# Moving three of sixteen state inputs from VectorE to GpSimd in a selective scan

**Profiler page.** How to read it: one execution, slowest core, us unless ns; L and a number is a source line. 1 busy time by engine, 2 the same in 40 slices (tenths; PEclk the granted TensorE clock), 3 DMA queues, 4 the chain that set the end, 5 groups by cost and what they waited for, 6 DMA issues and landing times. The chain is left out here.

```text
span 2429.4 us, 35682 instructions
## 1 busy us (share of the span) xinstructions
PE 2176.5 (90%) x11932; PEld 1652.7 (68%) x11932; DVE 1724.6 (71%) x3391; ACT 1156.1 (48%) x2266; POOL 1169.5 (48%) x1035
## 2 busy tenths in 40 slices
PE   7999789999999999999969998998887989877898
PEld 5777668888888888888857786686333334323587
DVE  6454367777676777777665543877888999899776
ACT  4333255565555556555543332422574656644431
POOL 2122355666565656666322222341377776767242
PEclk9999989999999999999989999999898989989899
DMA  3000100000000000000020000001000000000101
GB/s 109 1 1 1 53 10 1 4 12 10 1 9 8 10 1 1 1 1 1 1 74 1 1 1 16 27 14 30 1 1 0 1 0 1 1 0 0 35 21 35
DMA packets 26169, 30.04 MB, mean 12 GB/s; under 512 B 5745, under 2 KB 23409, under 8 KB 25986
## 3 DMA queue, kind: packets, MB, share of 16 engines
q1 hardware_dynamic: 25986, 27.73, 3.6%
HBM read 25.63 MB, written 2.10 MB: 11 GB/s over the span
## 5 line engine op out<-in xcount | busy, mean ns | idle before, releaser
L2121 POOL TENSOR_TENSOR mamba_state_times_C<-mamba_state,mamba_C_on_all 128x512 f32<-128x512 f32 x256 | 340.7, 1352 | 162.3 <-DVE mamba_state L2585 114.9
L1554 POOL TENSOR_SCALAR attn_prob<-attn_prob,attn_inv_row_sum,attn_step_gate 128x256 f32<-128x256 f32 (+7 forms) x256 | 211.7, 828 | 252.7 <-DVE attn_inv_row_sum L1869 250.6
L103 POOL TENSOR_TENSOR gffn_hiddenT_lo<-gffn_gate_up,gffn_hiddenT_hi 128x512 fp32r<-128x512 f32 x88 | 114.4, 1300 | 402.5 <-ACT gffn_hiddenT_hi L790 402.0
L1780 ACT CAST attn_probT_hi<-banks 128x512 fp32r<-128x512 f32 (+3 forms) x384 | 172.3, 484 | 234.8 <-PE banks L1668 234.8
L2194 PE MATMUL banks<-mamba_state_times_C,all_ident 128*128 128x512 f32 x512 | 273.8, 636 | 7.0 <-POOL mamba_state_times_C L2121 5.6
L103 DVE TENSOR_TENSOR attn_probT_lo<-banks,attn_probT_hi 128x512 fp32r<-128x512 f32 (+3 forms) x384 | 200.1, 549 | 59.3 <-ACT attn_probT_hi L1780 58.2
L1862 DVE TENSOR_REDUCE attn_row_max<-banks 128x1 f32<-128x256 f32 (+7 forms) x256 | 192.1, 751 | 65.4 <-PE banks L1659 62.5
L1772 ACT ACTIVATE attn_prob<-banks,attn_minus_max 128x256 f32<-128x256 f32 (+7 forms) x256 | 192.6, 752 | 38.9 <-DVE attn_minus_max L1864 38.7
L2413 ACT ACTIVATE banks<-mamba_delta,mamba_A 128x512 f32<-128x512 f32 x244 | 168.2, 691 | 66.6 <-DVE mamba_state L2585 64.9
L107 PE MATMUL banks<-attn_probT_hi,attn_v_hi 128*128 128x256 f32 (+1 forms) x640 | 184.8, 289 | 15.5 <-DVE attn_probT_lo L103 15.5
L1668 PE MATMUL banks<-all_ident,attn_prob 128*128 128x128 f32 x1152 | 173.3, 278 | 17.6 <-DVE attn_probT_lo L103 17.6
(11 more groups left out here) (405 smaller groups left out, 6556.4 us busy)
## 6 DMA issues: line engine op xcount, KB each, us to landing
rffn_w<-in_f_w SPq DMA_DIRECT2D x16, 256.0 KB, 2.8
gffn_raw_w<-in_f_gate_proj_w SPq DMA_DIRECT2D x2, 1408.0 KB, 6.7
gffn_raw_w<-in_f_up_proj_w SPq DMA_DIRECT2D x2, 1408.0 KB, 9.6
gffn_raw_w<-in_f_down_proj_w SPq DMA_DIRECT2D x2, 1408.0 KB, 7.1
all_x<-in_x SPq DMA_DIRECT2D x4, 512.0 KB, 11.4
attn_wq<-in_at_wq SPq DMA_DIRECT2D x4, 512.0 KB, 4.0
attn_wo<-in_at_wo SPq DMA_DIRECT2D x4, 512.0 KB, 3.9
rffn_w<-in_f_w SPq DMA_DIRECT2D x16, 128.0 KB, 2.7
```

Source lines behind the costliest of these rows:

```text
L103: return eng.tensor_tensor(lo, value, hi.bitcast(F32), ALU.subtract)
L1554: pl.tensor_scalar(pr, pr, rden[:, n:n + 1], step_gate[:, b, i, h:h + 1], ALU.mult, ALU.mult).then_inc(s_sp, 1)
L1780: act.copy(pT.hi[:, lo:lo + width, i % TB * P:(i % TB + 1) * P], turn[part % 2][:, 0:width * P].rearrange("p (j q) -> p j q", j=width)).th ...
L2121: pl.tensor_tensor(hc[:, g % HCR, :], h[:, g % HR, :], call[:, g // C % 2, :], ALU.mult).then_inc(s_hc, 1)
```

**Timings so far.**

- measured, median of 3 runs: 2436.32 us
- the profiled execution's own time: 2431.15 us
- its span in the profile: 2429.4 us
- scans of the Mamba stage: 1729 to 2244 us of the span
- busy over the whole span: TensorE 2176.5 us, VectorE 1724.6 us, ScalarE 1156.1 us, GpSimd 1169.5 us
- granted TensorE clock over the span: 0.958

**Task.**

```
x, z  = split(in_proj(hidden))                    # 512 channels each
x     = silu(conv1d(x, 4 taps, causal) + conv_b)
dt_lo, B, C = x_proj(x)                           # 16 + 16 + 16 numbers per token
delta = softplus(dt_proj(dt_lo) + dt_bias)
A     = -exp(A_log)                               # 512 x 16
# scan over the tokens t, for every channel and each of 16 states n:
h[t,n] = h[t-1,n] * exp(delta[t] * A[n]) + delta[t] * x[t] * B[t,n]
y[t]   = sum over n of h[t,n] * C[t,n]  + D * x[t]
out    = out_proj(y * silu(z))
```

**Patch.** For states 4, 8 and 12 of each chunk the state's input is made by GpSimd in four instructions, one for each tile, spread over the scans 10, 7, 5 and 3 before the state's first scan. They write a buffer of their own, and read B from a copy in SBUF, which ScalarE makes of `bankBC`; the matmul for it comes three states early. VectorE leaves `state_inputs` out for these states, and its scans read the other buffer. TensorE's matmul for C of these states waits for ScalarE's last copy, not for VectorE's input. The matmul that sums a product comes three scans later in TensorE's order instead of two. To make room in SBUF, `e` (exp of minus abs) now lies in the buffer of the padded x, with waits that keep the two uses apart.

```diff
-        e = pool.sb("exp_minus_abs", [P, C, BLK])
+        e = xpad[:, :, HIST:]
...
+        ball = pool.sb("B_on_all", [P, BLK])
+        other_inp = pool.sb("state_input_by_pool", [P, C, BLK])
...
+        POOL_STATES = (4, 8, 12)
+        POOL_INPUTS = {n * C - 10: (n, 0) for n in POOL_STATES}
+        POOL_INPUTS.update({n * C - 7: (n, 1) for n in POOL_STATES})
+        POOL_INPUTS.update({n * C - 5: (n, 2) for n in POOL_STATES})
+        POOL_INPUTS.update({n * C - 3: (n, 3) for n in POOL_STATES})
+        B_LEAD, Y_LAG = 3, 3
+
+        def pool_steps(step):
+            return step // S * len(POOL_STATES) + sum(n < step % S for n in POOL_STATES)
+
+        def dve_steps(step):
+            return step - pool_steps(step)
...            # GpSimd, ahead of the product of scan j
+                    if j in POOL_INPUTS:
+                        n, c = POOL_INPUTS[j]
+                        mine = pool_steps(ch * S + n)
+                        if c == 0:
+                            pl.wait_ge(s_Bs, mine + 1)
+                            pl.wait_ge(s_dx, 2 * ch + 2)
+                        pl.tensor_tensor(other_inp[:, c, :], dx[:, ch % 2, c, :], ball[:, :], ALU.mult).then_inc(s_di, 1)
...            # TensorE
+                    if n + B_LEAD - 1 in POOL_STATES:
+                        pe.wait_ge(s_Bs, pool_steps(step + B_LEAD - 1) + 1)
                     pe.matmul(bankBC[:, :], pick[:, n:n + 1]...).then_inc(s_B, 1)
+                def b_for_pool(step):
+                    pe.wait_ge(s_Cs, step - B_LEAD + 1)
+                    pe.matmul(bankBC[:, :], pick[:, step % S:step % S + 1]...,
+                              bc3[:, step // S % 2, :], start=True, stop=True).then_inc(s_Bo, 1)
                 def c_on_all(step):
-                    pe.wait_ge(s_db, step + 1)
+                    if step % S in POOL_STATES:
+                        pe.wait_ge(s_Cs, step)
+                    else:
+                        pe.wait_ge(s_db, dve_steps(step) + 1)
...
-                        if j % C == 0 and j:
-                            b_on_all(step + 1) if step % S < S - 1 or ch < CHS - 1 else None
+                        if j % C == 0 and step % S + B_LEAD in POOL_STATES:
+                            b_for_pool(step + B_LEAD)
+                        if j % C == 0 and j and (step + 1) % S not in POOL_STATES and step + 1 < CHS * S:
+                            b_on_all(step + 1)
...
-                        if g >= 2:
-                            ysum(g - 2)
+                        if g >= Y_LAG:
+                            ysum(g - Y_LAG)
...            # ScalarE
+                def b_to_sbuf(step):
+                    act.wait_ge(s_Bo, pool_steps(step) + 1)
+                    if pool_steps(step):
+                        act.wait_ge(s_di, pool_steps(step) * C)
+                    act.copy(ball[:, :], bankBC[:, :]).then_inc(s_Bs, 1)
...
+                    if j % C == 0 and j // C + B_LEAD in POOL_STATES:
+                        b_to_sbuf(g // C + B_LEAD)
...            # VectorE
-                    if c == 0:
-                        dve.wait_ge(s_db, step + 1)
+                    if step % S in POOL_STATES:
+                        dve.wait_ge(s_di, pool_steps(step) * C + c + 1)
+                    elif c == 0:
+                        dve.wait_ge(s_db, dve_steps(step) + 1)
...
+                    fresh = other_inp[:, c, :] if step % S in POOL_STATES else inp[:, step % 2, c, :]
...
-                    if j % C == 2 and j < U - 2:
+                    if j % C == 2 and j < U - 2 and j // C + 1 not in POOL_STATES:
                         state_inputs(g // C + 1)
```

More of the change, by code:

```diff
@@ L2008, in mamba @@
         s_B, s_C, s_Cs = pool.sem("B_on_all"), pool.sem("C_on_all"), pool.sem("C_in_sbuf")
+        s_Bo, s_Bs, s_di = pool.sem("B_for_pool"), pool.sem("B_in_sbuf"), pool.sem("input_by_pool")
         s_db, s_dA, s_h = pool.sem("input_ready"), pool.sem("decay_ready"), pool.sem("state_ready")
@@ L2173, in b_on_all @@
                         pe.wait_ge(s_Cs, step)
+                    if n + B_LEAD - 1 in POOL_STATES:
+                        pe.wait_ge(s_Bs, pool_steps(step + B_LEAD - 1) + 1)
                     pe.matmul(bankBC[:, :], pick[:, n:n + 1].broadcast_to([6 * S, P]), bc3[:, ch % 2, :], start=True, stop=True).then_inc(s_B, 1)
+                def b_for_pool(step):
+                    pe.wait_ge(s_Cs, step - B_LEAD + 1)
+                    pe.matmul(bankBC[:, :], pick[:, step % S:step % S + 1].broadcast_to([6 * S, P]),
+                              bc3[:, step // S % 2, :], start=True, stop=True).then_inc(s_Bo, 1)
                 def c_on_all(step):
-                    pe.wait_ge(s_db, step + 1)
+                    if step % S in POOL_STATES:
+                        pe.wait_ge(s_Cs, step)
+                    else:
+                        pe.wait_ge(s_db, dve_steps(step) + 1)
                     pe.matmul(bankBC[:, :], pick[:, step % S + S:step % S + S + 1].broadcast_to([6 * S, P]),
@@ L2300, in _ @@
                         job(ch, j)
-                        if g >= 2:
-                            ysum(g - 2)
-                ysum(CHS * U - 2)
-                ysum(CHS * U - 1)
+                        if g >= Y_LAG:
+                            ysum(g - Y_LAG)
+                for g in range(CHS * U - Y_LAG, CHS * U):
+                    ysum(g)
                 pe.wait_ge(s_ys, CHS * C)
@@ L2320, in take_x @@
                         act.wait_ge(s_hi, k + 1)
+                        if k:
+                            act.wait_ge(s_q, k * C)
                     act.copy(xpad[:, c, HIST:], bank[:, :]).then_inc(s_xe, 1)
@@ L2372, in take_abs @@
                         act.wait_ge(s_q, k * C)
+                    if c == 0 and k + 1 < CHS:
+                        act.wait_ge(s_hi, k + 2)
                     if k >= 2 and c == 0:
-                        act.wait_ge(s_db, (k - 1) * S)
+                        act.wait_ge(s_db, dve_steps((k - 1) * S))
+                        act.wait_ge(s_di, pool_steps((k - 1) * S) * C)
                     act.activation(e[:, c, :], bank[:, :], ACT.Abs).then_inc(s_ab, 1)
@@ L2437, in _ @@
                 act.preload_act_table_set("natural_log_exp_and_others")
+                keep_history(0)
                 for c in range(2):
@@ L2459, in _ @@
                     take_z(0, c, bankY[c - 1])
-                keep_history(0)
                 for n in range(2, NBLK):
@@ L2566, in state_inputs @@
                     ch = step // S
-                    dve.wait_ge(s_B, step + 1)
+                    dve.wait_ge(s_B, dve_steps(step) + 1)
                     if step % S == 0:
@@ L2584, in scan @@
                     first = last[:, c, j // C:j // C + 1] if ch % NCH else 0.0
-                    dve.tensor_tensor_scan(h[:, g % HR, :], decay_bank(g)[:, :], inp[:, step % 2, c, :], first,
+                    fresh = other_inp[:, c, :] if step % S in POOL_STATES else inp[:, step % 2, c, :]
+                    dve.tensor_tensor_scan(h[:, g % HR, :], decay_bank(g)[:, :], fresh, first,
                                            ALU.mult, ALU.add).then_inc(s_h, 1)
```

**Effect.** Slower: a run takes 0.60% more time than it did.

The changed kernel takes 2449.68 us (median of 6 runs, 2446.96 to 2458.62) against 2435.39 us before (6 runs, 2432.05 to 2442.42). The ratio is 1.0060, with a 95% interval of 1.0043 to 1.0076: slower by 0.6%, where 2419 us were forecast. The profiled executions differ by 2445.2 - 2429.4 = 15.8 us. GpSimd's first and last product with C start 512.7 us apart before (1730.8 and 2243.5) and 524.0 us apart after (1733.8 and 2257.8), so 11.3 us of it lie within the scans. The profiled execution of before (2431.15 us) was one of its quick ones, so single traces here are good to a few us only.

The account below looks back on a forecast made before the run. The prediction took VectorE to pace the scans, TensorE second, with a 27.1 us ceiling. It summed 3 x 4.5 + 5.5 = 19 us, less about 1.5 us, to 17.5 us saved: 2419 us, range 2408 to 2433 us.

Parts of the forecast that it names:

- The gain that was forecast: Scan stage: 19 us saved over four chunks, less about 1.5 us for copies and waits, so 17.5 us.
- VectorE sets the pace, so two thirds of its saving stay even in the first three chunks: First three scan chunks: VectorE paces, TensorE is second limit; 4.5 of 6.8 us saved in each.
- The last chunk keeps nearly all of its 6.8 us: Last scan chunk, TensorE busy only 93.12 us: 5.5 us of VectorE's saving should remain.
- GpSimd can carry it: States 1 to 12: GpSimd's 25.4 us per four states fit VectorE's 26.6 us, so few waits; 61 us added in all.
- The rival that was priced at 2460 us: GpSimd's inputs collide with VectorE's accesses, take 2.35 us each, VectorE waits; slower by over 0.5% had chance 0.09.
- 1.5 us for the extra copies of B and the waits around them: Scan stage: ScalarE's extra copies and the new waits around them cost about 1.5 us of the 19 us.
- A later sum lets TensorE run past late products: TensorE in the first three chunks: the later sum lets it pass late products, supporting the 4.5 us each; no separate size.
- TensorE's 62.8 us of waiting for VectorE's input falls away for three states in sixteen: TensorE's idle time in the scans: of 62.8 us waiting for VectorE's input, three states in sixteen lose the wait.

**Why the prediction was wrong.**

**The main cause.** The gain that was forecast does not exist, because in the first three of the four chunks of scans TensorE is a second limit beside VectorE, and the change leaves TensorE's work as it was. With VectorE's twelve inputs left out and nothing put in their place the kernel took 2434.30 us, against 2434.50 us before, and VectorE's waits before its scans grew by 21 us (36.7 to 58.1 us). With some 50 us of TensorE's matmuls taken out of the stage the same omission was worth 14.3 us (2428.46 to 2414.19 us; about 7 us either way), and those waits grew by only 7.6 us. On top of a gain of nothing came the price of the new exchange: putting back just the twelve early matmuls of B and ScalarE's copies of them made it 2443.36 us, 9.1 us more.

**VectorE sets the pace, so two thirds of its saving stay even in the first three chunks.** This step failed. It was read from busy shares: VectorE was busy for 118 of 131 us. TensorE was busy 113 to 118 us of the same 131 us. The prediction called it the second limit and still credited 4.5 of 6.8 us a chunk; no row gave these two thirds. The two engines take turns: TensorE's program is in order, with the matmul for C behind the next chunk's projections, convolution and earlier sums; ScalarE's is in order too, with decays behind the copy of C; and a scan needs its decay. A VectorE that arrives earlier waits there. At the first state fed by GpSimd it stood idle for 3.24 us, where before it had made an input for 2.26 us and then idled 0.98 us before the same scan: all of the saved time came back. Over all scans its idle time went from 37 to 68 us. The credit of 4.5 us for each of these chunks measured nothing: with the inputs left out for free they took 132.9, 136.8 and 136.1 us in one trace (from a copy of C by ScalarE to the same copy of the next chunk), against 132.7, 136.7 and 133.3 us before.

**The last chunk keeps nearly all of its 6.8 us.** The mechanism was right. TensorE has no next chunk to prepare there. Leaving the inputs out for free shortened that chunk by 4.9 us against the kernel before (98.8 to 93.9 us) and by 7.3 us against the kernel that only moved `e` (101.2 us), where 5.5 us were written. The real change kept 2.1 us (96.7 us).

**GpSimd can carry it.** Right, in rate and in price. Its 48 inputs took 1.27 us each, 61 us, and VectorE waited 0.4 us for them. Cutting them to 16 of 512 columns left the time at 2448.82 us. The rival that was priced at 2460 us, collisions that slow these instructions to 2.35 us, did not come: the slowest took 1.287 us. That rival's sum was also wrong in itself: its 93 us hold 48 of a chunk's 64 products and were set against the 87 us of all 64; with all of them, 64 x 1.35 + 12 x 2.35 = 115 us. The time did end on the slower side, but by another way.

**1.5 us for the extra copies of B and the waits around them.** This term was mis-sized; it measured 9.1 us. (In that pair of kernels TensorE's twelve early matmuls, 5.1 us, come back too. The kernel before has them as well, at a later place, so a part of the 9.1 us may be theirs.) The copies are only 7.0 us of an engine that is busy under two thirds of the time, but they stand in two in-order programs and use the one bank that B and C share. With them, ScalarE waited 13.1 us for TensorE, TensorE 9.8 us for the copies, and VectorE's wait for decays rose from 42.5 to 60.2 us.

**A later sum lets TensorE run past late products.** It did: where this was the only difference, the wait of its weight loads for GpSimd's products fell from 36.3 to 16.3 us. But the sign of what it is worth was wrong. TensorE waited longer for VectorE's inputs instead (65.0 to 82.8 us), and GpSimd longer for TensorE. Four product buffers mean that GpSimd's product g needs the sum of product g - 4, and a sum placed one scan later comes behind one scan's more of TensorE's other work. GpSimd's wait for the sums rose from 15.4 to 81.4 us, and the time from 2441.79 to 2445.55 us. In the full change the wait is 55.0 us, and the kernel with GpSimd's inputs but the old place of the sum stands at a ratio of 1.0037, the full change at 1.0060. The intervals of these ratios overlap, so that the waits are shown and the price of some 4 to 6 us is likely but not settled.

**TensorE's 62.8 us of waiting for VectorE's input falls away for three states in sixteen.** Only in small part. With GpSimd's inputs and the sum at its old place the wait was 57.5 us in 30 waits, against 65.0 us in 39 in the kernel that only moved `e`: 7.5 us less, where three sixteenths are 12 us. The later sum put it up again, to 69.3 us in the full change. And TensorE's work stayed the same, so what it waited less here bought no time.

**What was not priced.** The kernel with only `e` moved into the padded x buffer stood at a ratio of 1.0019 (1.0002 to 1.0036), 3.7 us, of which its trace shows nothing in the scans. Whether this is real and where it lies stays open. Nor was the clock priced, and some of the slower kernels had a slightly lower granted clock. With the copies back it was 0.9515 in the median against 0.9535 without them, and at the slope that the runs of the kernel before show (an estimate from 28 runs, 1.8 us for 0.001) 3 to 4 of the 9.1 us go with it. Whether the new order lowers the clock or the clock fell by chance stays open. The clock is not the whole price: the kernel with GpSimd's inputs, the copies of B and the old place of the sum had 0.9545 in the median, against 0.954 before, and still took 2445.60 us against 2438.05 us.

The steps add up to the 14.3 us measured, with the last as what is left over: about 0 for the work taken off VectorE (the moved `e` included), 8 to 9 us for the exchange of B, nothing for GpSimd's work, and the rest, some 5 us, for the later sum. Taken alone the later sum measured 3.8 us. Each of these prices is uncertain by several us.

**What to carry to other kernels.**

Two engines at 90% and 86% of a stage, as here, can both be limits: before pricing an offload, leave the work out with nothing in its place, as the upper bound of what the offload can give. When work moves to another engine, price the hand-over (the bank, the copy, and its place in each in-order program) apart from the work; here the work was free and the hand-over cost some 9 us. A consumer that is placed later in an in-order program with the same number of buffers ahead of it makes its producer wait (15.4 to 81.4 us here). Whether one more buffer cures that was not tried.

The Trainium skill, in "Perfetto Trace Analysis", section "Optimizing Scalar/DVE Operations", says that offloading from a saturated VectorE to GpSimd may make sense, but might not help since the two share an SBUF read port. Here it did not help, as the rule warns, but for another reason than the port: GpSimd's 48 instructions ran at 1.27 us and added nothing.

**What the hardware showed that was not expected.**

Twelve scans (three in each chunk) take their decay from SBUF and not from a PSUM bank, so both their inputs lie in SBUF. Their durations spread from 1.21 to 2.31 us (ns, minimum, median, maximum, for the six of them in the first and third chunk; before, then after):

```profile
L2585 DVE TENSOR_TENSOR_SCAN mamba_state<-mamba_decay_ahead,mamba_state_input x6: 1209/1256/2223, 1789.6 to 2064.6; 128x512 f32<-128x512 f32 x6
```

```profile
L2637 DVE TENSOR_TENSOR_SCAN mamba_state<-mamba_decay_ahead,amba_state_input_by_pool x6: 1210/2224/2309, 1794.8 to 2080.8; 128x512 f32<-128x512 f32 x6
```

Scans with their decay in a bank stay within 1.19 to 1.29 us in both kernels. After the change the two groups of six averaged 1.92 and 1.93 us in place of 1.57 and 1.61 us, 12 scans x 0.34 us = 4 us of VectorE's time given back. This is not only GpSimd's added work: with its inputs cut to 16 columns they still averaged 1.74 us, and with the later sum alone, and no inputs on GpSimd, 1.76 and 1.66 us. What counts is when GpSimd's instructions fall beside them. The Trainium skill, "SBUF — State Buffer", section "Who interferes with whom", says that a VectorE instruction with two SBUF inputs contends with a GpSimd instruction that reads SBUF, and one with at most one SBUF input, outside the two-port modes, does not. The traces agree: the slow ones (2.2 us) are found only among the scans with both inputs in SBUF, and GpSimd's products, which read SBUF, run beside them (its slowest took 2.28 us). As GpSimd's load made no difference to the time, this was not what decided.

The granted TensorE clock was 0.94 over the scans before and 0.93 after, with dips to its lower level of 1.2 GHz at different places: 0.54 from 1950 to 1960 us before, 0.50 from 1820 to 1830 us after, where TensorE was busy for the whole 10 us. They add to the scatter of single chunks, which is why the verdicts above go by the timed ratios. The trace with the copies put back had such a stretch in chunk 1 (0.50 from 1800 to 1810 us) and in chunk 3 (0.51 from 2100 to 2110 us). The time of a run goes with its mean granted clock: of 28 runs of the kernel before, the one at 0.961 took 2424.18 us and the one at 0.950 took 2442.03 us. The median clock was 0.954 in these 28 runs and 0.952 in the changed kernel's.
